# The end of an attention pipeline and the place of some squares in a fused perceiver block

**Profile.** How to read it: one execution, slowest core, us unless ns; L and a number is a source line. 1 busy time by engine, 2 the same in 40 slices (tenths; PEclk the granted TensorE clock), 3 DMA queues, 4 the chain that set the end, 5 groups by cost and what they waited for, 6 DMA issues and landing times.

```text
span 357.9 us, 9240 instructions
## 1 busy us (share of the span) xinstructions
PE 266.9 (75%) x3429; PEld 217.2 (61%) x3429; DVE 245.8 (69%) x675; ACT 155.8 (44%) x358; POOL 206.2 (58%) x192
## 2 busy tenths in 40 slices
PE   1887956965999999998650111389999989989890
PEld 0655835744677676766420000279999988989890
DVE  3796583599899999999637777644656749557330
ACT  2276905223354453534114800316657647557350
POOL 4739742443575766755100470333988898898753
PEclk9988975996799999999655555559999999999997
DMA  7991000080010000000009540014273766736122
GB/s 245 376 383 52 3 0 0 13 343 3 16 33 17 17 29 15 31 18 30 19 15 296 196 142 25 16 46 144 29 263 51 253 145 178 264 49 197 19 33 29
DMA packets 24738, 36.09 MB, mean 101 GB/s; under 512 B 1921, under 2 KB 19329, under 8 KB 24577
## 3 DMA queue, kind: packets, MB, share of 16 engines
q1 hardware_dynamic: 21632, 31.45, 25.4%
q0 software_dynamic: 3072, 4.20, 7.0%
HBM read 29.35 MB, written 6.29 MB: 100 GB/s over the span
## 4 chain that ended last, share of the span: by engine, by line
PE 41%; DVE 34%; issue 11%; POOL 4%; ACT 3%; DMA 2%; DVEq 1%; SPq 1%; POOLq 0%; ACTq 0%
PE bank L1570 10%; PE bank L1562 8%; PE bank L1415 5%; PE bank L1454 4%; DVE CTX L1142 4%; PE bank L1323 3%; DVE CTX L1263 3%; DVE X L1058 3%; POOL W2l L610 2%; DVE X L1037 2%; PE bank L1333 2%; DVE X L1047 2%; DVE mx L1043 2%; PE bank L1444 2%; DVE X L1033 2%
## 5 line engine op out<-in xcount | busy, mean ns | idle before, releaser
L610 POOL TENSOR_TENSOR W2l<-V,W2h 128x1024 fp32r<-128x1024 f32 x16 | 42.0, 2629 | 0.0
L570 POOL TENSOR_TENSOR X<-X,cf 128x512 f32<-128x512 f32 x16 | 16.6, 1039 | 41.7 <-DVE X L1037 37.6
L1562 PE MATMUL bank<-XETf,CTX 128*128 128x256 f32 x128 | 39.7, 393 | 0.1
L1570 PE MATMUL bank<-W2h,rounded 128*128 128x256 f32 x128 | 37.0, 289 | 3.8 <-POOL W2l L610 3.4
L1562 PE MATMUL bank<-rounded,W1h 128*128 128x256 f32 x128 | 38.8, 385 | 0.0
L640 POOL DMA_INDIRECT out<-CTX,IDX x16 | 28.5, 1780 | 14.6 <-DVE CTX L1263 12.4
L1570 PE MATMUL bank<-W2l,rounded 128*128 128x256 f32 x128 | 35.9, 280 | 0.0
L1570 PE MATMUL bank<-W2h,HMl 128*128 128x256 f32 x128 | 35.8, 280 | 0.0
L1454 PE MATMUL bank<-w_o,AT 128*128 128x264 f32 x64 | 26.0, 497 | 12.4 <-DVE X L1062 7.8
L1415 PE MATMUL bank<-rounded,XTh 128*128 128x512 f32 (+1 forms) x128 | 32.4, 379 | 0.8 <-issue 0.8
L804 ACT ACTIVATE bank<-bank,cols 128x256 f32<-128x256 f32 x64 | 26.0, 444 | 15.6 <-PE bank L1562 13.1
(11 more groups left out here) (211 smaller groups left out, 748.9 us busy)
## 6 DMA issues: line engine op xcount, KB each, us to landing
CTX<-in_w SPq DMA_DIRECT2D x16, 512.0 KB, 6.8
V<-in_w SPq DMA_DIRECT2D x8, 1024.0 KB, 5.7
CTX<-in_ctx SPq DMA_DIRECT2D x4, 1024.0 KB, 11.9
X<-in_x SPq DMA_DIRECT2D x4, 512.0 KB, 6.8
out<-RES SPq DMA_DIRECT2D x16, 128.0 KB, 1.7
normed_rows<-RES SPq DMA_DIRECT2D x4, 512.0 KB, 2.9
CTX<-in_b SPq DMA_DIRECT2D x1, 1024.0 KB, 9.4
V<-in_w_qkv SPq DMA_DIRECT2D x1, 768.0 KB, 13.3
```

The source lines that it names most:

```text
L610: nc.gpsimd.tensor_tensor(W2l[:, f, :], W2[:, j, f, :], W2h[:, f, :].bitcast(F32), ALU.subtract).then_inc(w2l_ready, 1)
L1562: last = nc.tensor.matmul(bank[f // 2][:, (f % 2) * CAP:(f % 2 + 1) * CAP], w[:, f * P:(f + 1) * P], x, start=k == 0, stop=k == len(passes ...
L1570: last = nc.tensor.matmul(bank[4 + h][:, 0:D], x[:, f, h * P:(h + 1) * P], w[:, f, :], start=f == 0 and k == 0, stop=f == FC - 1 and k == ...
```

**Old kernel.**

| | before |
|---|---|
| median of 3 runs | 359.77 us |
| profiled execution | 359.73 us |
| span of its trace | 357.9 us |
| TensorE (PE) busy | 266.9 us, 75% |
| VectorE (DVE) busy | 245.8 us, 69% |
| GpSimd (POOL) busy | 206.2 us, 58% |
| ScalarE (ACT) busy | 155.8 us, 44% |
| chain that ended last | PE 41%, DVE 34%, issue 11%, POOL 4%, ACT 3% |

**Reference program.**

```python
x = x + xattn(layernorm(x), ctx, lens)   # h = rmsnorm(x) @ W_in.T + b_in, plus a decayed running sum of
                                         # rmsnorm(ctx)[..., :256], picked per token
x = x + attn(layernorm(x))               # xn = rmsnorm(x) * norm_w
...
    scores = jnp.einsum('bhqd,bhkd->bhqk', q, k) * scale
    scores = jnp.where(causal, -jnp.inf, scores)
    out = jnp.einsum('bhqk,bhkd->bhqd', jax.nn.softmax(scores, axis=-1), v)
    return xn + out @ Wo.T + bo
x = x + ffn(layernorm(x))                # router softmax, each expert takes its top 256 tokens, fc1, gelu, fc2,
                                         # weighted scatter-add
```

**Patch.** In the projection stage the copy of G goes from tile 8 to tile 10 of ScalarE's loop, and the squares of context tiles 12 to 15 go from tiles 10 and 11 of the loop to its end; GpSimd's gains for tiles 12 to 15 go behind the rest `wl_qkv`. In the drain (steps 16 to 19) VectorE and TensorE get orders of their own, `last_steps`. On VectorE sums and shares come first, the statistics and x2 of older tiles behind, x2 of tiles 13 to 15 one step later, and the logits in step 18. On TensorE the halves of the output product are not interleaved with the mixed values any more: in step 16 the product of tile 13 comes ahead of the mixed values of tile 14, in step 17 the product of tile 14 behind those of tile 15. For tile 15 ScalarE copies only one of the two head parts, and VectorE multiplies the other out of PSUM and adds (`values_added`) in place of GpSimd's addition.

```diff
--- before.py
+++ after.py
@@ -544,10 +544,11 @@
                 nc.gpsimd.tensor_copy(bo_all[:, c, :], col("bo", c).broadcast_to([P, P])).then_inc(bv_ready, 1)
             pool.wait_ge(g_ready, 1)
             all_blocks(range(0, H8))
-            gains(range(H8, NT))
+            gains(range(H8, 3 * QT))
             for c in range(DC):
                 pool.wait_ge(wh_ready, c + 1)
                 nc.gpsimd.tensor_tensor(wl_qkv[:, c, 0:3 * D], w_qkv[:, c, :], wh_qkv[:, c, 0:3 * D].bitcast(F32), ALU.subtract).then_inc(wl_ready, 1)
+            gains(range(3 * QT, NT))
             all_blocks(range(H8, NT))
             pool.wait_ge(a_taken, NT)
             pool.wait_ge(s_late, 16)
@@ -581,7 +582,7 @@
                 nc.gpsimd.tensor_tensor(AT[:, :, :].rearrange("p c q -> p (c q)"), head_parts[:, 0, :], head_parts[:, 1, :], ALU.add).then_inc(at_ready, 1)
 
             def step(n, j):
-                if live(n - 3):
+                if live(n - 3) and not (isinstance(n, int) and n == NT + 2):
                     values_out(n - 3)
                 if live(n):
                     spread(n, j)
@@ -690,10 +691,10 @@
                 nc.scalar.activation(w_in[:, c, :], w_in[:, c, :], ACT.Copy, scale=col("g_res", c)).then_inc(win_ready, 1)
             for n in range(NT):
                 rows_turned(n)
-                if n == H8:
+                if n == H8 + 2:
                     act.wait_ge(g_done, 1)
                     nc.scalar.activation(G[:, :], bank[6][:, :], ACT.Copy).then_inc(g_ready, 1)
-                if 4 <= n < 12:
+                if 4 <= n < 10:
                     for k in range(2):
                         power_of(2 * (n - 4) + k)
                 if n in (H8 + 4, H8 + 5):
@@ -708,6 +709,8 @@
                     scaled(n - H8 - 2)
             scaled(H8 - 2)
             scaled(H8 - 1)
+            for n in range(3 * QT, NT):
+                power_of(n)
 
             def normed(t, j):
                 if later(t, 2):
@@ -741,7 +744,7 @@
                     act.wait_ge(at_ready, t)
                 for k in range(2):
                     by_head = bank[5 + k][:, 0:2 * D // 2].rearrange("p (c b r q) -> p c b r q", c=DC, b=2, r=2)
-                    for r in range(2):
+                    for r in range(1 if isinstance(t, int) and t == NT - 1 else 2):
                         to = head_parts[:, r, :].rearrange("p (c b k q) -> p c b k q", c=DC, b=2, k=2)[:, :, :, k, :]
                         last = nc.scalar.activation(to, by_head[:, :, :, r, :], ACT.Copy, scale=f32c("in_half")[:, r:r + 1])
                 last.then_inc(parts_ready, 1)
@@ -1083,7 +1086,40 @@
                 dve.wait_ge(logit_bias, 1)
                 then(nc.vector.tensor_tensor(logit[:, :, :], logit[:, :, :], bank[1][:, 0:NE].unsqueeze(1).broadcast_to([P, NT, NE]), ALU.add))
 
+            def last_steps(n):
+
+                if live(n - 2):
+                    sums(n - 2)
+                    shares(n - 2)
+                if live(n - 1):
+                    scores(n - 1)
+                if n == NT:
+                    moments_of_x2(n - 4)
+                else:
+                    if n == NT + 3:
+                        values_added(NT - 1)
+                    if live(n - 4):
+                        x2(n - 4)
+                        moments_of_x2(n - 4)
+                if n == NT + 2:
+                    token_logits()
+
+            def values_added(t):
+
+                dve.wait_ge(parts_ready, t + 1)
+                dve.wait_ge(pv_done, t + 1)
+                dve.wait_ge(o_done, t)
+                for k in range(2):
+                    to, even = (b.rearrange("p (c b k q) -> p c b k q", c=DC, b=2, k=2)[:, :, :, k, :]
+                                for b in (AT[:, :, :].rearrange("p c q -> p (c q)"), head_parts[:, 0, :]))
+                    odd = bank[5 + k][:, 0:2 * D // 2].rearrange("p (c b r q) -> p c b r q", c=DC, b=2, r=2)[:, :, :, 1, :]
+                    last = nc.vector.scalar_tensor_tensor(to, odd, f32c("in_half")[:, 1:2], even, ALU.mult, ALU.add)
+                last.then_inc(at_ready, 1)
+
             def step(n, j):
+                if isinstance(n, int) and n >= NT:
+                    last_steps(n)
+                    return
                 if live(n - 2):
                     sums(n - 2)
                 if live(n - 4):
@@ -1107,8 +1143,6 @@
                     dve.wait_ge(stat1_ready, NT)
                     norms(EPS_A, second, norm_a)
                     then(nc.vector.tensor_tensor(stddev[:, :], rr[:, NT:], ra[:, NT:], ALU.mult))
-                if isinstance(n, int) and n == NT + 1:
-                    token_logits()
 
             attention_steps(dve, step)
 
@@ -1476,7 +1510,28 @@
             turned(0, 0)
             pe.wait_ge(wl_ready, DC)
 
+            def last_steps(n, j):
+
+                if live(n - 1):
+                    scores(n - 1, (j + 1) % 2)
+                if n == NT:
+                    for half in range(2):
+                        output(n - 3, half)
+                if live(n - 2):
+                    mixed_inputs(n - 2)
+                    mixed(n - 2, (j + 2) % 4, 0)
+                    pe.wait_ge(pv_half, n - 1)
+                    mixed(n - 2, (j + 2) % 4, 1)
+                if n == NT:
+                    bias_logits()
+                elif live(n - 3):
+                    for half in range(2):
+                        output(n - 3, half)
+
             def step(n, j):
+                if isinstance(n, int) and n >= NT:
+                    last_steps(n, j)
+                    return
                 if live(n):
                     qkv(n)
                 if live(n + 1):
@@ -1496,8 +1551,6 @@
                         output(n - 3, half)
                     if live(n - 2):
                         mixed(n - 2, (j + 2) % 4, half)
-                if isinstance(n, int) and n == NT:
-                    bias_logits()
 
             attention_steps(pe, step)
```

**After the run.**

| | before | after |
|---|---|---|
| median | 359.05 us (4 runs, 357.16 to 360.76) | 354.25 us (4 runs, 353.67 to 354.81) |
| profiled execution | 359.73 us | 353.67 us |
| span of its trace | 357.9 us | 351.8 us |
| PE / DVE / POOL / ACT busy | 266.9 / 245.8 / 206.2 / 155.8 us | 258.4 / 245.3 / 206.0 / 156.1 us |

The account below looks back on a forecast made before the run. Neither stretch was taken to have a saturated engine: each is a chain of waits across engines ending on VectorE. Projection 2.2 plus drain 1.4 gives 3.6 us off 359.8, so 356.2 us, range 353.6 to 359.0.

Parts of the forecast that it names:

- ScalarE's blocked copy and the squares: Second half of the input projection: ScalarE's 3.29 us wait before copying G goes, 2.2 us gained up to the first normalization.
- tile 10 would be bound by VectorE's rsqrt chain: Projection: tile 10 needs the bank that VectorE frees at 33.17 us, so that is the new bound.
- tile 11 follows one period of 1.62 us later: Projection: tile 11 would run at 34.8 instead of 36.98 us, 2.2 us gained.
- the moved squares and gains would cost nothing: Projection: four squares fit ScalarE's idle time; GpSimd's gains for the last four tiles come later but ahead of their reader.
- The wait for the older product: Attention drain: VectorE waits 1.72 us for tile 13's output product before summing tile 15; 1.4 us would go.
- the exponentials of tile 15 set the start: Attention drain: with the sums ahead, these exponentials decide when VectorE sums tile 15; 1.4 us go.
- The statistics moved behind: Attention drain: putting VectorE's statistics later would give 0.2 us more.
- The handover of the last tile's addition to VectorE: Drain's tail: VectorE's addition stands behind other operations, 5.0 us against 4.8 us now, so it brings nothing.
- The slower side: Expert stage: granted clock stays lower one more 9 us slice, about 8 us, 364 us; slower by over 1% 0.06.

**Why the prediction was right, and which steps missed.**

The change made the kernel 4.8 us faster (354.25 against 359.05 us, 1.3%) by taking waits out of two stretches. The projection edits alone gave 356.50 us and the drain edits alone 356.47 us, each against 359.09 us. The main cause in the drain (from the sums of tile 14 to x2 of tile 15, 15.42 us instead of 17.59) is that VectorE sums the last tile before it waits for an older tile's product: these sums began 1.38 us behind the subtraction of their tile's maximum, and 2.76 us before. In the projection stage (21.21 us instead of 23.10, from VectorE's second rsqrt chain to the next one) it is that ScalarE copies rows ahead of a copy that has to wait and of four squares: TensorE could start tile 10 1.27 us sooner, counted from the rsqrt chain. Forecast were 356.2 us, 3.6 us faster, so the sum came out 1.2 us too small: by the traces the drain gave 0.8 more than forecast, the projection stage 0.3 less, and 0.7 lies in neither.

**ScalarE's blocked copy and the squares, 2.2 us forecast: the wait was right, the period behind it was not, and the size of the stage's gain is in part luck.** Forecast was that tile 10 would be bound by VectorE's rsqrt chain, and that everything behind would come 2.2 us earlier. The bound is right: TensorE's wait is now on VectorE's row, and tile 10 starts 0.90 us behind the chain's last operation (32.27 against 31.37 us) where it started 2.17 us behind it (34.50 against 32.33). G did not come later, as it had to wait for its producer anyway (29.17 against 30.14 us, 2.2 us ahead of the chain's last operation in both traces); the copies behind it did not wait with it any more. But the step "tile 11 follows one period of 1.62 us later" failed. It took the period from rows at full clock, and the matmuls of tiles 10 and 11 ran in part at the lower level (1.45 and 1.70 us, not 1.03; the granted clock from 32.2 to 37.2 us was 0.66): 2.73 us lay between their starts. Counted from the rsqrt chain, the residual of tile 13 came only 0.35 us earlier than before. In two kernels with the same projection stage whose clock stayed up (1.00 in the same stretch of one), it came 2.0 us earlier; how often each happens no run shows, with one trace for each kernel. A low TensorE clock was in the rows of before as well: the groups of tiles 9 and 10 took 1.76 and 1.89 us among those of 1.03. The Trainium skill, in "TensorE: Matmul & The Clock Gate", section "What's actually happening", says that the activity monitor runs free of the kernel's start, so that the same kernel meets different numbers of slow matmuls from run to run. These traces agree: the group of tile 11 took 1.70 us in one and 1.03 us in another, in kernels that differ only in the drain.

**What filled the sum up again was not forecast.** In the trace after, the stage was 1.89 us shorter, near the 2.2 of the forecast but by another path: 0.35 up to tile 13, 1.24 where VectorE prepares the columns for the router, 0.30 behind them. GpSimd's gains for the last four tiles, moved, left it waiting 2.06 us for a square just when VectorE prepared these columns, and VectorE's operations there took 0.18 us each instead of 0.39 to 0.47. With GpSimd's blocks GT put back beside them, the preparation took 2.17 us instead of 1.41 (2.65 before), and the stage 22.77 us instead of 21.21. The kernel as a whole was no slower for it (353.92 us), so this is shown as an effect within the stage and not as part of the gain. Forecast was that the moved squares and gains would cost nothing. They did cost nothing, but that GpSimd would then stand still beside VectorE was not seen.

**The wait for the older product, 1.4 us forecast: right.** From the subtraction of the maximum to the sums of tile 15 it took 2.76 us before and 1.38 after. The subtraction and the sums of tile 15, before:

```profile
172.84 0.69 DVE L1047 TENSOR_TENSOR X<-bank,mx 128x512 f32<-128x512 f32 x1
...
175.60 0.68 DVE L1051 TENSOR_REDUCE ssum<-X 128x16 f32<-128x512 f32 x1
```

and after, where the exponentials of tile 15 set the start, as forecast:

```profile
169.06 0.69 DVE L1050 TENSOR_TENSOR X<-bank,mx 128x512 f32<-128x512 f32 x1
...
170.44 0.69 DVE L1054 TENSOR_REDUCE ssum<-X 128x16 f32<-128x512 f32 x1 [0.36 <-ACT X L738]
```

The statistics moved behind gave 0.2, as forecast. Missing was a third term of 0.45 us. In the timeline before, the multiply of the shares of tile 14 and GpSimd's addition overlap:

```profile
170.07 0.72 POOL L581 TENSOR_TENSOR AT<-head_parts 128x256 f32<-128x256 f32 x1 [1.96 <-ACT head_parts L746]
170.21 1.14 DVE L1058 TENSOR_TENSOR X<-X,ssum 128x512 f32<-128x512 f32 x1
```

and after, with the statistics gone from ahead of it, VectorE starts first:

```profile
166.87 0.69 DVE L1061 TENSOR_TENSOR X<-X,ssum 128x512 f32<-128x512 f32 x1
166.94 1.21 POOL L582 TENSOR_TENSOR AT<-head_parts 128x256 f32<-128x256 f32 x1 [1.96 <-ACT head_parts L749]
```

Whoever starts second pays: VectorE 1.14 instead of 0.69 us before, GpSimd 1.21 instead of 0.72 after. The Trainium skill states this in "SBUF — State Buffer", section "SBUF: two separate sides": the port pair that the two engines share is locked by whichever starts first, for its whole instruction, where VectorE's operation has two inputs in SBUF, as here. These rows agree: the one that starts second is longer by 0.45 and 0.49 us, a little less than the 0.58 and 0.62 us for which the first still runs. From the sums of tile 14 (at 169.00 us before and 165.86 after) to those of tile 15 it thus took 4.58 us instead of 6.60.

**The handover of the last tile's addition to VectorE: forecast to bring nothing, and it cost something.** Set against before, the tail from x2 of tile 14 to x2 of tile 15 is 4.60 us instead of 4.83, so "brings nothing" (5.0 against 4.8 forecast) holds. But the comparison that mattered was with GpSimd's addition in the new order. With the addition given back to GpSimd, the tail took 3.10 us and the drain 13.92 instead of 15.42 us. The kernel took 351.12 us, 3.1 less than the changed one, but not all of that is the addition's: in its trace the projection stage took 19.53 instead of 21.21 us as well, in the same code at a higher clock. Before, the last mixed values ended behind the product of tile 14 (182.33 against 181.72 us) and the addition had to wait for them; in the new order they end ahead of it (174.58 against 176.64 us), and the addition can start as soon as that product is done. VectorE, in contrast, comes to it only behind x2 of tile 14, its statistics and three operations for the logits. Whether VectorE could do it as early as GpSimd, ahead of these, was not run.

**Which engine's order.** With TensorE's old interleaving put back, the drain took 15.94 us: 1.65 of the 2.17 us are VectorE's, the loss by the handover taken off already, and 0.52 are TensorE's. The early product of tile 13 is the lesser part.

**The slower side** (TensorE at its lower level for one more slice of 9 us among the experts) did not occur: the granted clock there was 0.96 in both traces.

**What stays open.** The medians give 4.8 us; the two stretches give 1.9 + 2.2 = 4.1 us in one pair of traces. Which of the projection's three edits (the place of G, of the four squares, of GpSimd's gains) gives how much was not run. The other 0.7 us cannot be placed: the stretch up to the rsqrt chain's end, which the edits leave as it is, varied from 31.04 to 32.77 us among eight traces (the two with the old projection stage are the longest, 32.33 and 32.77, but one with the new stage had 32.13), and the rest behind the drain from 170.23 to 171.39.

**What to carry to other kernels.**

In the drain of a software pipeline the order that serves the steady loop puts waits for old tiles ahead of work for the last one: put first on each engine what the last tile needs. Before handing a step over, work out again which engine is free once the order is new. In an in-order stream, a copy that waits for another engine delays everything behind it; work that needs nothing belongs ahead of it. Take a period from rows of the clock level that the stretch will have, and price both levels.

**What the runs showed of the hardware.**

The granted clock is not a property of the code: behind a TensorE wait of 2.05 us the same matmuls took 1.70 us in one trace and 1.03 us in another, and the stage they belong to 21.2 or 19.5 us. That is 1.7 us, more than one of the effects under study. And in proportion VectorE's small operations are hit hardest by GpSimd at work beside them: a 128x8 operation took 0.45 us on average instead of 0.18, while a 128x512 one took 1.14 instead of 0.69. Not every one is hit: a 128x16 copy took 0.19 us in the middle of GpSimd's run of GT blocks.
